# Top-p graph mixing: rows scaled out of PSUM by ACT, logits chunks without drains, a shorter search

**Profile.** How to read it: one execution, slowest core, us unless ns; L and a number is a source line. 1 busy time by engine, 2 the same in 40 slices (tenths; PEclk the granted TensorE clock), 3 DMA queues, 4 the chain that set the end, 5 groups by cost and what they waited for, 6 DMA issues and landing times.

```text
span 1910.8 us, 37016 instructions
## 1 busy us (share of the span) xinstructions
PE 1571.2 (82%) x11874; PEld 1368.0 (72%) x11874; DVE 1634.7 (86%) x3626; ACT 1296.0 (68%) x1162; POOL 1276.7 (67%) x2323
## 2 busy tenths in 40 slices
PE   6658888889488889889499889888888888988864
PEld 2447777777477777778458778777777777887764
DVE  6489988988898888887657999999999999999977
ACT  5758777777377777776157677777767667777723
POOL 2477777777457777776006777777777777777753
PEclk9879999999799999999799999999999999999987
DMA  2322222222122222222001422222222222322221
GB/s 62 89 86 86 74 78 73 84 79 84 53 75 73 84 79 84 84 84 70 21 1 38 146 84 87 82 72 73 79 78 87 82 81 87 90 83 74 75 71 45
DMA packets 158450, 144.04 MB, mean 75 GB/s; under 512 B 16752, under 2 KB 157168, under 8 KB 158192
## 3 DMA queue, kind: packets, MB, share of 16 engines
q1 hardware_dynamic: 158192, 141.17, 25.1%
HBM read 139.00 MB, written 2.10 MB: 74 GB/s over the span
## 4 chain that ended last, share of the span: by engine, by line
POOLq 34%; DVE 23%; issue 19%; PE 10%; DVEq 6%; ACT 2%; DMA 2%; POOL 2%; ACTq 1%; SPq 0%
POOLq L205 31%; DVE e L552 7%; DVE cand L570 5%; DVE win L567 5%; PE pv L947 3%; PE sacc L911 3%; DVEq L633 2%; DMA s_ring<-in_adj_t 2%; DVE cand L591 1%; DVEq L611 1%; PE aux L933 1%; PE sacc L871 1%; DVE top L582 1%; ACT junk L429 1%; ACTq L423 1%
## 5 line engine op out<-in xcount | busy, mean ns | idle before, releaser
L447 ACT ACTIVATE pt<-aux 128x512 f32<-128x512 f32 x512 | 286.3, 595 | 333.0 <-PE aux L933 309.1
L421 ACT ACTIVATE junk<-e,stats 128x4096 uint8<-128x4096 f32 x128 | 474.7, 3709 | 30.9 <-POOL stats L253 26.5
L933 PE MATMUL aux<-ident,e 128*128 128x128 f32 x2048 | 322.4, 285 | 119.1 <-ACT pt L447 77.7
L412 ACT ACTIVATE e<-e,stats 128x4096 f32<-128x4096 f32 x64 | 237.4, 3710 | 183.0 <-DVE e L552 182.6
L570 DVE MAX8 cand<-win 128x8 f32<-128x256 f32 x1040 | 352.8, 411 | 9.5
L933 PEld LDWEIGHTS aux<-ident,e 128*128 128x128 f32 x2048 | 249.1, 147 | 137.0 <-ACT pt L447 76.3
L567 DVE SCALAR_TENSOR_TENSOR win<-e,stats 128x2048 f32<-128x2048 f32 x128 | 301.5, 2355 | 47.9 <-POOL stats L331 37.0
L947 PE MATMUL pv<-xaE,pt 128*128 128x129 f32 x2048 | 285.6, 285 | 55.8 <-DVE hE L702 55.8
L947 PE MATMUL pv<-hE,pt 128*128 128x129 f32 x2048 | 285.3, 284 | 51.1 <-DVE xaE L698 51.1
L911 PE MATMUL sacc<-hE,s_ring 128*128 128x129 f32 x2048 | 290.1, 281 | 39.6 <-DVE xf L714 33.4
L947 PEld LDWEIGHTS pv<-xaE,pt 128*128 128x128 f32 x2048 | 263.3, 200 | 64.5 <-DVE hE L702 62.5
(11 more groups left out here) (176 smaller groups left out, 2100.4 us busy)
## 6 DMA issues: line engine op xcount, KB each, us to landing
s_ring<-in_adj_t SPq DMA_DIRECT2D x1024, 128.0 KB, 2.1
e<-in_x SPq DMA_DIRECT2D x4, 512.0 KB, 6.0
out<-e SPq DMA_DIRECT2D x8, 256.0 KB, 2.3
win<-in_u_t SPq DMA_DIRECT2D x4, 64.0 KB, 1.9
ident<-in_ident SPq DMA_DIRECT2D x1, 64.0 KB, 5.8
w<-in_w_tt SPq DMA_DIRECT2D x1, 64.0 KB, 3.5
k_hi<-in_gain SPq DMA_DIRECT2D x1, 64.0 KB, 9.2
k_hi<-in_shift SPq DMA_DIRECT2D x1, 64.0 KB, 5.3
```

The costliest lines, as they stand in the source:

```text
L421: a_(junk[:], ring(s, t)[:], ACT.Sign, bias=m[f"t{n}"][:, v:v + 1], scale=-1.0, accum_out=m[f"g{n}"][:, v:v + 1]).then_inc((g0_ready, g1_r ...
L447: a_(pt[idx % NPT][:], aux[i % 2][:], ACT.Copy).then_inc(tiles_copied, 1)
L933: last = tr(aux[q % 2][:, P * m:P * (m + 1)], buf[:, P * t:P * (t + 1)], ident[:])
```

**Starting point.**

- time, median of 3 runs: 1915.88 us (1913.55 to 1917.03)
- time of the profiled execution: 1912.65 us
- its span in the trace: 1910.8 us
- PE busy: 1571.2 us (82%), 11874 instructions
- DVE busy: 1634.7 us (86%), 3626 instructions
- ACT busy: 1296.0 us (68%), 1162 instructions
- POOL busy: 1276.7 us (67%), 2323 instructions
- L552, DVE, logits chunk to SBUF with the minimum so far: x192, 1283 ns each
- the same for the first chunk of a tile, with no earlier minimum: x64, 1224 ns each
- L698 and L714, DVE, the two scalings of step 0: x16 each, 425 ns each
- L447, ACT, one transposed unit to SBUF: x512, 595 ns each
- DVE idle before L567 (the window), ended by POOL L331 (`hi`): 37.0 us in all

**Computes.**

```python
def _top_p_attention(X, W1, W2, W3):              # X (4096, 128)
    q = X @ W1.T @ W2.T
    k = X @ W3.T
    logits = q @ k.T                              # (4096, 4096)
    probs = softmax(logits, axis=-1)
    idx = argsort(-probs, axis=-1)
    sp = take_along_axis(probs, idx, axis=-1)
    cs = cumsum(sp, axis=-1)
    keep_sorted = cs - sp < 0.9
    mask = zeros(probs.shape, bool).at[rows, idx].set(keep_sorted)
    A = probs * mask
    return A / maximum(A.sum(-1, keepdims=True), 1e-12)

h = maximum(layernorm(x), 0.0)
R = adj + eye(4096)
R = R / R.sum(-1, keepdims=True)
Z, Xf, Xa = 0, h, h
for n in range(2):                                # the two steps
    A = _top_p_attention(Xa, W1, W2, W3)
    Xf = R @ Xf
    Xa = A @ Xa
    Z = Z + Xf @ U1[n].T + Xa @ U2[n].T
out = x + layernorm(h + Z) * ln_g + ln_b
```

**Modification.** Four things are changed. (1) In step 0, DVE only takes the reciprocals of the sums in `pv` and `sacc`; ACT reads PSUM and scales the rows, between its two exponentials. The first unit of the propagation stays on DVE. (2) TensorE issues the third logits chunk of a pair after two transpose units and one propagation, and the later ones with one propagation behind each; DVE drains no more between chunks, each chunk leaves its own minimum, and a separate small reduction (`lowest`) takes the tile's minimum. (3) The search takes its difference from `d` once, handles both tiles in one instruction where there were two, and has one drain less. (4) The factor from the mean logit, which GpSimd made with two operations a tile, comes from a one-column exponential on ACT.

```diff
--- before.py
+++ after.py
...
@@ -240,11 +241,8 @@
                 t = 2 * pr + v
                 m = tile_stats(pr, v)
                 z, t0, sig, a, b = (m[n] for n in ("z", "t0", "sig", "a", "b"))
-                pool.wait_ge(max_ready, s * T + t + 1)
-                op(ts(a, m["negm"], mu_row[:, t:t + 1], MU_MIN, ALU.add, ALU.max))
-                op(tt(a, INV_E, a, ALU.pow))
                 pool.wait_ge(z_ready, s * T + t + 1)
-                op(ts(a, z, a, None, ALU.mult))
+                op(ts(a, z, m["over"], MOST, ALU.mult, ALU.min))
                 op(tt(b, a, SMALL, ALU.pow))
                 op(ts(b, b, 1.0, 1e-9, ALU.subtract, ALU.max))
                 op(tt(sig, b, HALF, ALU.pow))
@@ -409,6 +407,7 @@
                 m = stat[pr % 3]
                 buf = ring(s, t)
                 act.wait_ge(max_ready, s * T + t + 1)
+                a_(m["over"][:, v:v + 1], m["negm"][:, v:v + 1], ACT.Exp, bias=mu_row[:, t:t + 1], scale=-1.0)
                 a_(buf[:], buf[:], ACT.Exp, bias=m["negm"][:, v:v + 1], scale=-1.0,
                    accum_out=m["z"][:, v:v + 1]).then_inc(z_ready, 1)
                 act.drain()
@@ -453,6 +452,10 @@
                         for c in range(CHUNKS):
                             xf_features(c)
                     exp(s, p + 1, 0)
+                    if s == 0 and p >= 2:
+                        scaled_rows(p - 2)
+                    if s == 0 and p >= 1:
+                        scaled_features(rx_units(p - 1)[-1])
                     exp(s, p + 1, 1)
                     transposed(2)
                     below(s, p + 1, 0, 0)
@@ -466,12 +469,35 @@
                     below(s, p + 1, 0, 1)
                     transposed(2)
                     below(s, p + 1, 1, 1)
+                elif s == 0:
+                    transposed(4)
+                    scaled_rows(p - 2)
+                    if rx_units(p - 1):
+                        scaled_features(rx_units(p - 1)[-1])
                 if (s, p) == (STEPS - 1, PAIRS):
                     transposed(2)
                     for g in range(GROUPS - 1):
                         transposed(2)
                         final_normal(g)
                 transposed(16 - done)
+                if (s, p) == (0, PAIRS):
+                    scaled_rows(PAIRS - 1)
+
+            def scaled_rows(pr):
+
+                act.wait_ge(attend_sum, pr + 1)
+                for v in range(2):
+                    last = a_(row_tile(xaE, 2 * pr + v), pv[:, DE * v:DE * v + D], ACT.Copy,
+                              scale=ainv[pr % 2][:, v:v + 1])
+                last.then_inc(pv_read, 1)
+
+            def scaled_features(r):
+
+                act.wait_ge(degree_ready, r)
+                for v in range(2):
+                    t = 2 * r + v
+                    last = a_(xf[:, D * t:D * (t + 1)], sacc[:, DE * v:DE * v + D], ACT.Copy, scale=rinv[:, t:t + 1])
+                last.then_inc(rx_read, 1)
             def final_normal(g):
@@ -518,7 +544,7 @@
                 op(v_.tensor_reduce(ks[:], ks_part[:], AX.X, ALU.add))
                 v_.tensor_scalar(ks16[:], ks[:], 1.0 / N, None, ALU.mult).then_inc(mean_key, 1)
                 dve.wait_ge(mean_logits, s + 1)
-                v_.tensor_scalar(mu_row[:], sacc[:, 0:T], LS, math.log(N), ALU.mult, ALU.add).then_inc(mean_read, 1)
+                v_.tensor_scalar(mu_row[:], sacc[:, 0:T], -LS, -math.log(N), ALU.mult, ALU.add).then_inc(mean_read, 1)
                 dve.drain()
             def projected(j):
@@ -536,23 +562,24 @@
                         last = v_.tensor_tensor(rows, by_tile(bank, 4), rows, ALU.add)
                 last.then_inc(proj_read, 1)
-            def evacuate(s, pr, v, chunks=range(NCH)):
-
-                t = 2 * pr + v
-                gt = s * T + t
-                buf = ring(s, t)
-                negm = stat[pr % 3]["negm"][:, v:v + 1]
-                for c in chunks:
-                    i = gt * NCH + c
-                    if gt >= RING:
-                        dve.wait_ge(tiles_transposed, 8 * (gt - RING) + 2 * (c + 1))
-                    dve.wait_ge(logits_ready, i + 1)
-                    last = c == NCH - 1
-                    low = negm if last else mx[:, NCH * v + c:NCH * v + c + 1]
-                    v_.tensor_scalar(buf[:, CH * c:CH * (c + 1)], lg[i % 2][:], -LS,
-                                     mx[:, NCH * v + c - 1:NCH * v + c] if c > 0 else None, ALU.mult, ALU.min,
-                                     accum_out=low).then_inc(max_ready if last else logits_read, 1)
+            def evacuate(s, pr, i):
+
+                v, c = divmod(i, NCH)
+                gt = s * T + 2 * pr + v
+                n = gt * NCH + c
+                if gt >= RING:
+                    dve.wait_ge(tiles_transposed, 8 * (gt - RING) + 2 * (c + 1))
+                dve.wait_ge(logits_ready, n + 1)
+                v_.tensor_scalar(ring(s, 2 * pr + v)[:, CH * c:CH * (c + 1)], lg[n % 2][:], -LS, None, ALU.mult, ALU.min,
+                                 accum_out=mx[:, i:i + 1]).then_inc(logits_read, 1)
+                if i == NCH:
                     dve.drain()
+                    lowest(pr, 0)
+
+            def lowest(pr, v):
+
+                v_.tensor_reduce(stat[pr % 3]["negm"][:, v:v + 1], mx[:, NCH * v:NCH * (v + 1)], AX.X, ALU.min
+                                 ).then_inc(max_ready, 1)
             c3 = cand[:].rearrange("p (v s m) -> p v s m", v=2, m=8)
             LH, V8, TC, TS, HI, A1, A2 = (sm[:, 2 * i:2 * i + 2] for i in range(7))
@@ -569,6 +596,10 @@
                     for sg in range(WC // SEG):
                         v_.max(c3[:, v, WC // SEG * c + sg, :], win[:, SEG * sg:SEG * (sg + 1)])
                     dve.drain()
+
+            def by_two(buf, w):
+
+                return buf[:].rearrange("p (v c) -> p v c", v=2)[:, :, 0:w]
             def window_search(s, k, tiles):
@@ -582,9 +613,11 @@
                         v_.max(top[:, NTOP * v + 8 * r:NTOP * v + 8 * (r + 1)], cand[:, NSEG * 8 * v:NSEG * 8 * (v + 1)])
                     dve.drain()
                     if r == 0:
-                        v_.tensor_tensor(A1[:, a:b], LH[:, a:b], d[:, a:b], ALU.is_le)
+                        v_.tensor_tensor(A1[:, a:b], LH[:, a:b], d[:, a:b], ALU.subtract)
                     if r == 1:
-                        v_.scalar_tensor_tensor(V8[:, a:b], A1[:, a:b], 4.0, V8[:, a:b], ALU.mult, ALU.add)
+                        v_.tensor_scalar(A2[:, a:b], A1[:, a:b], 0.0, 4.0, ALU.is_le, ALU.mult)
+                    if r == 2:
+                        v_.tensor_tensor(V8[:, a:b], V8[:, a:b], A2[:, a:b], ALU.add)
                     if r < ROUNDS[s] - 1:
                         for v in tiles:
                             cv = cand[:, NSEG * 8 * v:NSEG * 8 * (v + 1)]
@@ -592,14 +625,12 @@
                         dve.drain()
                 for v in tiles:
                     c = slice(NTOP * v, NTOP * v + w)
-                    v_.tensor_tensor_scan(pre[:, c], ones[:, 0:w], top[:, c], LH[:, v:v + 1], ALU.mult, ALU.subtract)
+                    v_.tensor_tensor_scan(pre[:, c], ones[:, 0:w], top[:, c], A1[:, v:v + 1], ALU.mult, ALU.subtract)
                 dve.drain()
-                for v in tiles:
-                    c = slice(NTOP * v, NTOP * v + w)
-                    v_.scalar_tensor_tensor(wn[:, c], pre[:, c], d[:, v:v + 1], top[:, c], ALU.is_le, ALU.mult)
-                dve.drain()
-                op(v_.tensor_reduce(TC[:, a:b], wn[:].rearrange("p (v c) -> p v c", v=2)[:, a:b, 0:w], AX.X, ALU.max))
-                op(v_.tensor_tensor(OK[:, a:b], TC[:, a:b], V8[:, a:b], ALU.is_ge))
+                op(v_.scalar_tensor_tensor(by_two(wn, w)[:, a:b], by_two(pre, w)[:, a:b], 0.0, by_two(top, w)[:, a:b],
+                                           ALU.is_le, ALU.mult))
+                op(v_.tensor_reduce(TC[:, a:b], by_two(wn, w)[:, a:b], AX.X, ALU.max))
+                v_.tensor_tensor(OK[:, a:b], TC[:, a:b], V8[:, a:b], ALU.is_ge)
             def all_rows(i):
@@ -618,6 +649,7 @@
                 c = slice(tiles[0], tiles[-1] + 1)
                 window_search(s, pr % 3, tiles)
+                dve.drain()
                 v_.tensor_tensor(TS[:, c], OK[:, c], TC[:, c], ALU.mult)
                 all_rows(0)
                 dve.drain()
...
@@ -692,16 +725,19 @@
                 dve.wait_ge(tiles_used, 16 * gp + 16)
                 z3 = pv[:, 0:2 * DE].rearrange("p (t d) -> p t d", d=DE)
                 inv = sm[:, 40:42]
-                op(v_.reciprocal(inv, z3[:, :, D]))
                 if s == 0:
-                    rows = by_tile(xaE[:, 2 * DE * pr:2 * DE * (pr + 1)], 2, DE)[:, :, 0:D]
-                    last = v_.tensor_tensor(rows, z3[:, :, 0:D], inv.unsqueeze(2).broadcast_to([P, 2, D]), ALU.mult)
+                    v_.reciprocal(ainv[pr % 2][:], z3[:, :, D]).then_inc(attend_sum, 1)
                 else:
+                    v_.reciprocal(inv, z3[:, :, D])
+                dve.drain()
```

(66 more changed lines are left out.)

**Effect.** Run time went down by 0.81%.

| | before | after |
|---|---|---|
| time, median | 1916.45 us (1913.55 to 1917.73, 4 runs) | 1901.69 us (1898.32 to 1903.88, 4 runs) |
| span of the profiled execution | 1910.8 us | 1902.1 us |

The ratio is 0.9919, with a 95% interval of 0.9906 to 0.9932: faster by about 15 us, where 42 us had been forecast.

A forecast was written before the change was run, and what follows sets the result against it. It took VectorE as setting the pace, with GpSimd's floor of 49.8 us a pair close behind in step 0. Gains of 14 x 1.5 + 14 x 1.5 = 42 us gave 1874 us, between 1840 and 1902.

The forecast's parts named there:

- VectorE sets the pace before the change: In the steady state VectorE runs almost without a break; a pair of row tiles takes 52.2 us in step 0.
- There are 2.5 us of slack between `hi` and the window, so GpSimd allows a period of 49.8 us: Step 0: GpSimd's last search result is out at 406.41, VectorE's window starts at 408.87; GpSimd's floor is 49.8 us a pair.
- From the window's start to the end of the masks are 36.7 us, from there to `hi` 13.1; with 1 us for ACT's scalings the period of step 0 will be 50.7, and the step gains 14 x 1.5 = 21 us: Step 0: GpSimd, stalled until the mask ends, then needs 13.1 us; the period becomes 50.7 us, 1.5 us less a pair.
- ACT's scalings ahead of its second exponential delay the shortfall, from which GpSimd makes `t1`, by 1 us: Step 0: ACT's scalings come before the second exponential and delay the shortfall that GpSimd waits for by about 1 us.
- VectorE alone would gain 4.3 us a pair in step 0: Step 0: no 2.23 us wait for the third chunk, closer chunks, scalings moved to ACT, shorter search: 4.3 us a pair.
- Step 1 gains 1.5 us a pair, 21 us: Step 1: VectorE hardly waits for chunks (4.7 us in 700), so it gains about 1.5 us a pair over 14 pairs.

**Why the prediction was wrong.**

The kernel became faster, but by 15 us (ratio 0.9919), not by the 42 us forecast, and the time lay at the upper end, just inside the range of 1840 to 1902 us.

**The main cause: the pace of step 0 after the change is a loop through GpSimd and ACT, of which VectorE's logits copies, search and scalings, the work that the change made lighter, are no term.** GpSimd works in program order: `hi` of one pair, then the first threshold `t0` of the next (8.1 us), then ACT's passes with it (18.5 us), then GpSimd again until the next `hi` (25.5 us). That is 52.2 to 52.5 us a pair after the change, and it was 52.2 before. VectorE enters by stalling GpSimd: an operation of 0.3 us that meets one of its window pieces lasts 2.4 us, one that meets a mask over 4. Taking 16 drains out of GpSimd's chain, with nothing else changed, brought the kernel after from 1902 to 1847 us and its period in step 0 to 48.5 us. Two operations a tile put back on GpSimd brought it to 1946 us, above the kernel before. That the scalings do not count is shown by putting those of step 0 back on VectorE, which left step 0 as long as it was; for the logits copies and the search it is read from the trace and was not tried. In step 1 it is TensorE's new order that took the gain, 12 us of it.

Point by point:

- *VectorE sets the pace before the change.* This held. With 16 drains taken out of GpSimd's chain in the kernel before, `t0` lay ready 4.5 us ahead of ACT and `hi` 5.6 us ahead of the window, and the period was still 52.3 us.
- *There are 2.5 us of slack between `hi` and the window, so GpSimd allows a period of 49.8 us.* This is the step that failed. The 2.5 us were read as time that the chain could lose or VectorE gain. But the end of `hi` is also the start of the next pair's `t0`, so a delay of `hi` goes around through ACT. The trace before showed it: the two ends of `hi` stood 52.2 us apart. Five more small operations in that chain, 1.7 us by their durations, made the kernel before 74 us slower, although 2.5 us lay free.
- *From the window's start to the end of the masks are 36.7 us, from there to `hi` 13.1; with 1 us for ACT's scalings the period of step 0 will be 50.7, and the step gains 14 x 1.5 = 21 us.* Measured 52.4 us (median); from its second `hi` to its last the step gained 0.5 us. The first term came out at 36.4 us, the second at 15.8. It took for granted that GpSimd would be as far as before when the masks stall it. It was not. VectorE's windows now start the moment `hi` is out, and so they stall two operations on the way to `t0` and not one, 2.4 us each. That returns what the two removed operations had saved. ACT starts its passes 8.1 us behind `hi` instead of 7.5, and the masks hit the chain before `t1` is done (10.3 us from shortfall to `t1`, before 2.5).
- *ACT's scalings ahead of its second exponential delay the shortfall, from which GpSimd makes `t1`, by 1 us.* This did not matter. ACT waits for `t0` for 3.8 us behind that exponential. With the rows scaled by VectorE again step 0 took the same 755.5 us (755.3 with ACT), and VectorE's wait for `hi` took up the difference.
- *VectorE alone would gain 4.3 us a pair in step 0.* The mechanism was right and its size was a bit high. The chunks are 1.30 us apart, from 1.46. With GpSimd's chain shortened, VectorE goes from 51.9 to 48.3 us, 3.6 us less. The wait for the third chunk did not go away by the new order alone: it became 3.0 us, since TensorE arrives late when ACT is held up. With the shorter chain it fell to 0.55 us.
- *Step 1 gains 1.5 us a pair, 21 us.* In the traces it gained 8.2 from its first `hi` to its last. Here GpSimd's chain was not what mattered most (16 drains less in it, in the kernel after, took 5.6 us off this stretch and 45 off the same stretch of step 0). The new order on TensorE, with the propagations behind the chunks, took the gain. TensorE idles for 3.3 us ahead of the third chunk, the matmuls of the chunks then run at the lower clock and take 0.63 us instead of 0.38, and VectorE waits for them. Before the change TensorE idled and ran at the lower clock about as much (mean granted clock 0.97 in both), but ahead of and on products that VectorE does not read at once. With TensorE's old order in step 1 alone the kernel took 1889.94 us, 12 us less, and VectorE's waits for chunks in that step fell from 18.4 to 6.2 us.

What gave the 15 us is not one part. The factor's move from GpSimd to ACT alone gave nothing measurable in the kernel before (0.9984, interval 0.9965 to 1.0003). The whole change without that move, the factor left on GpSimd, gave a slower kernel (1.0144). Which of VectorE's parts, the missing drains or the shorter search, gave what step 1 gained was not tried apart. Before the change two limits stood next to each other, VectorE's round of 51.9 us and the loop of 52.2; each part relieves one and leaves, or worsens, the other. Shortening GpSimd's chain in the kernel before gave only 0.7%, and in the kernel after 2.9%.

The trace shows operations of GpSimd of 0.2 to 0.7 us that last over 4 us, up to 5.0, when they meet a mask of VectorE of 4.5 us, and end within 0.6 us of that mask's end. The Trainium skill, page "SBUF — State Buffer", section "SBUF: two separate sides", puts this as a port pair shared by the two engines, held by one instruction for its whole length, by VectorE also when it has two inputs in SBUF and the operation of GpSimd reads SBUF. The trace agrees: the stalls come with the masks and the windows (both inputs in SBUF) and not with the chunks that VectorE reads from PSUM, where a short operation takes its 0.2 us.

**What to carry to other kernels.**

Slack ahead of one consumer is not slack: follow each result to all that starts behind it, program order on its own engine included, and add up every loop from a point to the same point one iteration later. If two loops are within a few tenths of a microsecond of each other, a change that relieves one is worth nearly nothing until the other is shortened too; here 3.0% instead of 0.8%. And when work is moved away from ahead of a wait on TensorE, look at what is left there to keep it busy, and who reads what comes next: 3.3 us of nothing and 3 us at the lower clock came to lie ahead of and on the matmuls for which VectorE waits.

**What the runs showed that was not expected.**

- A chain of GpSimd operations on one or two values a row, mostly 0.2 us each, takes 0.34 us from one to the next with a drain between and 0.15 us where two stand side by side without. With 16 of the drains of a pair gone the part from `t1` to `hi` went from 23.7 us (kernel before, step 0) to 20.7, about 0.19 us for each, and the kernel after lost 55 us, more than the whole change had brought.
- Five operations that take 1.7 us lengthened the period by 3.2 us, and two that take 1.2 us lengthened the kernel by 43 us, or 1.4 us for each of 30 pairs: what meets a VectorE window or mask waits for all of it, so a small shift of a short operation may cost 2.3 or 4.4 us, or nothing.
- In step 1 the clock was at its lower level for about 3 us behind an idle stretch of TensorE of 3.3 us, inside a stretch of 670 us whose mean granted clock was 0.97. The mean was 0.97 before the change and with the old order too: the kernels differ not in how long the clock is low but in which matmuls it falls on, 0.63 us each for logits that are waited for, or 1.98 us for eight products that are not.
